# A four-layer graph network on one core: 1563 edge columns for 1568, uneven pieces, waits by group, and a histogram with half of its low digits on ScalarE

**Trace summary.** One profiled execution on the slowest core, in us unless ns is written; L12 is line 12 of the kernel. 1 busy time (PEld: TensorE's weight loads), 2 busy tenths in 40 slices (PEclk: granted clock), 3 DMA queues, 4 the chain that ended last, 5 costly groups with the idle time before them and its releaser, 6 DMA issues. The chain is left out here.

```text
span 13405.4 us, 94250 instructions
## 1 busy us (share of the span) xinstructions
PE 5140.7 (38%) x26901; PEld 3464.6 (26%) x26901; DVE 5114.0 (38%) x16881; ACT 2301.6 (17%) x6620; POOL 9729.5 (73%) x10218
## 2 busy tenths in 40 slices
PE   7766662466665000000044544655646511000002
PEld 5555552244443000000022323333323310000002
DVE  9866763466665232332301010010000052445543
ACT  1433331244442000000011111111111100000000
POOL 1777777777777777777677777777777767777775
PEclk6877776677876555555555555555555555555555
DMA  1222222122211122222111111111111151222222
GB/s 39 64 51 56 51 56 80 44 58 58 58 55 43 44 53 54 56 57 51 36 32 33 28 34 27 28 34 28 29 33 28 23 172 28 72 74 75 63 75 66
DMA packets 900941, 685.61 MB, mean 51 GB/s; under 512 B 672652, under 2 KB 830476, under 8 KB 889676
## 3 DMA queue, kind: packets, MB, share of 16 engines
q1 hardware_dynamic: 570780, 487.64, 12.0%
q0 software_dynamic: 326560, 191.43, 8.8%
q10 hardware_dynamic: 3088, 0.51, 0.0%
HBM read 373.74 MB, written 305.14 MB: 51 GB/s over the span
## 5 line engine op out<-in xcount | busy, mean ns | idle before, releaser
L600 POOL DMA_INDIRECT rec<-slot,place x1568 | 1510.9, 964 | 491.1 <-issue 473.5
L1385 POOL DMA_INDIRECT flow<-message,turn x1568 | 1502.7, 958 | 500.5 <-issue 478.1
L1054 POOL DMA_INDIRECT l1got<-table,far x1568 | 1498.2, 956 | 500.9 <-issue 500.9
L964 POOL DMA_INDIRECT got<-table,far x1568 | 1488.5, 949 | 496.2 <-issue 477.6
L1054 POOL DMA_INDIRECT l3got<-table,far x1568 | 1481.0, 945 | 499.9 <-issue 499.9
L1377 POOL DMA_INDIRECT comb<-table,far x1568 | 1480.6, 944 | 477.9 <-issue 477.9
L1150 PE MATMUL banks<-fix_diag,ones 128*128 128x512 f32 x4 | 4.2, 1142 | 4263.4 <-DVE fix_diag L1174 4263.4
L1410 DVE COPY message<-far 128x56 int32<-128x56 int32 x28 | 7.1, 255 | 3129.3 <-DMA flow<-message,turn 3129.2
L1456 PE MATMUL banks<-ident,comb 128*80 128x128 f32 x1568 | 404.1, 416 | 1840.7 <-DMA comb<-table,far 1840.7
L1150 PEld LDWEIGHTS banks<-fix_diag,ones 128*128 128x128 f32 x4 | 1.0, 310 | 4264.7 <-DVE fix_diag L1174 4264.7
L1456 PEld LDWEIGHTS banks<-ident,comb 128*80 128x80 f32 x1568 | 296.5, 207 | 1897.1 <-issue 1863.6
(11 more groups left out here) (319 smaller groups left out, 13296.9 us busy)
## 6 DMA issues: line engine op xcount, KB each, us to landing
sums<-l3out SPq DMA_DIRECT2D x28, 3808.0 KB, 11.4
rank0row<-lows SPq DMA_DIRECT2D x56, 896.0 KB
rank1row<-lows SPq DMA_DIRECT2D x56, 896.0 KB
sums<-l1out SPq DMA_DIRECT2D x28, 1120.0 KB, 4.5
spread<-zeros SPq DMA_DIRECT2D x126, 224.0 KB
came<-flow SPq DMA_DIRECT2D x14, 1904.0 KB, 12.0
rec<-slot,place POOLq DMA_INDIRECT x1568
got<-table,far POOLq DMA_INDIRECT x1568
```

The source lines that it names most:

```text
L600: pool.indirect_dma_start(rec, bass.IndirectOffsetOnAxis(ap=place[u][:, j:j + 1], axis=0), slots[u][:, j, :], None).then_inc(s_put[u], 16)
L964: pool.indirect_dma_start(got[i % 3][:, j, :], None, table0, bass.IndirectOffsetOnAxis(ap=far[0][:, i * CW + j:i * CW + j + 1], axis=0))\
L1054: pool.indirect_dma_start(self.gots[i % 2][:, j, :], None, self.table, bass.IndirectOffsetOnAxis(ap=far[self.k][:, i * CW + j:i * CW + j + ...
L1385: pool.indirect_dma_start(flow, bass.IndirectOffsetOnAxis(ap=turn[:, at:at + 1], axis=0), message[(i - 1) % 2][:, j, :], None).then_inc(s_ ...
```

**Old kernel.**

| | before |
|---|---|
| median of 3 runs | 13396.0 us |
| the profiled execution's own time, its span | 13407.23 us, 13405.4 us |
| GpSimd busy | 9729.5 us (73%) |
| TensorE busy | 5140.7 us (38%) |
| VectorE busy | 5114.0 us (38%) |
| ScalarE busy | 2301.6 us (17%) |
| DMA | 685.61 MB, mean 51 GB/s |

**Task.**

```
h = relu(layernorm(x)); x = x + relu([h, mean over dst of h[src]] @ W + b)          # layer 0
h = relu(layernorm(x)); x = x + attention(q[dst], k[src], v[src], 4 heads of 8)      # layer 1, softmax by dst
h = relu(layernorm(x)); x = x + mlp([sum over dst of mlp_f(h[dst], h[src], edge_attr),
                                     sum over src of mlp_b(h[src], h[dst], edge_attr)])  # layer 2
h = relu(layernorm(x)); x = x + mean over 4 heads of softmax-by-src sums of (h @ w)[dst]  # layer 3
```

**Patch.** The columns become NC = 1563 (200064 places), while tables of digits stay NT = 1568 wide and the last five columns hold the padding id. The pieces become 26 of 56 columns and three of 40, 36 and 31; semaphore totals and slices follow. In layer 2 the scatter of a piece waits for each group of four columns. In the softmax passes the expanded near rows go to PSUM instead of over their SBUF tile. The weight loads move from ScalarE's queue to SyncE's. In the first histogram VectorE makes B and only the first four columns' A of a group of eight; for the other four ScalarE makes sign(e - low + 0.5), counted in a bank of its own, and one matmul with a difference matrix turns those step counts into counts at the end.

```diff
-NC = 1568
+NC = -(-E // P)
+NT = 1568
...
-PC = NC // CW
+WIDTHS = [CW] * 26 + [40, 36, 31]
+PC = len(WIDTHS)
...
+            def make_first_half(self, dve, g):
+                u, n, at = g % self.depth, self.columns // GC, slice(g * self.columns, (g + 1) * self.columns)
+                digits = [of[:, at].rearrange("p (n c) -> p n c", c=GC).unsqueeze(2).to_broadcast([P, n, values, GC])
+                          for of, values in ((self.low, P), (self.high, NB))]
+                dve.tensor_tensor(self.B[u][:, :, :, :], digits[1], self.steps(n)[:, :, 0:NB, :], ALU.is_equal)
+                return dve.tensor_tensor(self.A[u][:, 0:1, :, :], digits[0][:, 0:1, :, :], self.steps(1), ALU.is_equal)
+
+            def count_halves(self, pe, g, bank, step, step_bank, last):
+                for j in range(self.columns):
+                    h, c = j // GC, j % GC
+                    left = step[:, c, :] if h else self.A[g % self.depth][:, 0, :, c]
+                    ins = pe.matmul((step_bank if h else bank)[:, 0:NB], left, self.B[g % self.depth][:, h, :, c],
+                                    start=g == 0 and c == 0, stop=last and h == 1 and c == GC - 1, skip_group_check=True)
+                return ins
...
                     @block.scalar
                     def _(act):
...
-                        load_weights(act)
-                        turned0.act(act)
-                        act.wait_ge(s_weights, weight_loads[0])
+                        act.wait_ge(s_level, 1)
+                        for g in range(HR):
+                            if g >= 3:
+                                act.wait_ge(s_hist, g - 2)
+                            for j in range(GC):
+                                ins = act.activation(step[g % 3][:, j, :], iof[:, :], ACT.Sign, bias=level[:, g, j:j + 1], scale=1.0)
+                            ins.then_inc(s_step, 1)
+                            if g == 8:
+                                turned0.act(act)
...
+                        dve.tensor_scalar(level[:, :, :], low[0][:, :].rearrange("p (g n c) -> p g n c", n=2, c=GC)[:, :, 1, :], -1.0, 0.5,
+                                          ALU.mult, ALU.add).then_inc(s_level, 1)
                         for g in range(HR):
                             if g >= 3:
                                 dve.wait_ge(s_hist, g - 2)
-                            hist0.make(dve, g).then_inc(s_hot, 1)
+                            hist0.make_first_half(dve, g).then_inc(s_hot, 1)
...
                     @block.tensor
                     def _(pe):
                         for g in range(HR):
                             pe.wait_ge(s_hot, g + 1)
-                            hist0.count(pe, g, psum[0], g == 0, g == HR - 1).then_inc(s_hist, 1)
+                            pe.wait_ge(s_step, g + 1)
+                            hist0.count_halves(pe, g, psum[0], step[g % 3], psum[1], g == HR - 1).then_inc(s_hist, 1)
...
+                        pe.wait_ge(s_stepped, 1)
+                        pe.matmul(psum[0][:, 0:NB], unstep[:, :], stepped[:, :], start=False, stop=True, skip_group_check=True).then_inc(s_unstep, 1)
...
                         if i >= 1:
-                            pool.wait_ge(s_out2, i * PG)
                             pool.wait_ge(s_ids, i)
-                            for j in range(CW):
-                                at = (i - 1) * CW + j
+                            for j in range(WIDTHS[i - 1]):
+                                at = piece(i - 1).start + j
+                                if j % GC == 0:
+                                    pool.wait_ge(s_out2, group(i - 1) + j // GC + 1)
                                 pool.indirect_dma_start(flow, bass.IndirectOffsetOnAxis(ap=turn[:, at:at + 1], axis=0),
                                                         message[(i - 1) % 2][:, j, :], None).then_inc(s_flow[(i - 1) % 2], 16)
...
+                self.near = banks[:, 4:8, :].rearrange("p b w -> p (b w)")[:, 0:CW * NW].rearrange("p (c w) -> p c w", w=NW)
...
-                        ins = dve.tensor_tensor_scan(nr[:, :, f], mask, nr[:, :, f], 0.0, ALU.mult, ALU.add)
+                        ins = dve.tensor_tensor_scan(nr[:, :, f], mask, loaded[:, :, f], 0.0, ALU.mult, ALU.add)
```

More of the change, by code:

```diff
@@ L27 @@
 HG = 8
-GR = NC // GC
+GR = NT // GC
 SC = 28
-SL = NC // SC
+SL = NT // SC
 SG = SC // GC
@@ L116, in gnn_kernel @@
         Hs = sb("Hs", [P, NBP, D], F32)
[L117 to L120, removed]
+        near = [sb(f"near{k}", [P, NT], I32) for k in range(2)]
+        far = [sb(f"far{k}", [P, NT], I32) for k in range(2)]
+        keep = [sb(f"keep{k}", [P, NT], BF16) for k in range(2)]
+        turn = sb("turn", [P, NT], I32)
         iof = sb("iof", [P, P], F32)
@@ L231, in node_tables @@
             link(dve.scalar_tensor_tensor(last[:, :], seed[k][:, :], -1.0, count[k][:, :], ALU.add, ALU.add))
-            link(dve.tensor_scalar(lasti[k][:, :], last[:, :], 0.0, None, ALU.max))
+            link(dve.tensor_scalar(lasti[k][:, :], last[:, :], 0.0, float(ER - 1), ALU.max, ALU.min))
             link(dve.tensor_scalar(first[:, :], seed[k][:, :], dump[:, 0:1], None, ALU.subtract))
@@ L434, in gnn_kernel @@
         with Scope() as c:
-            idso = [sb(f"idso{k}", [P, NC], I32, c) for k in range(2)]
-            low = [sb(f"low{k}", [P, NC], BF16, c) for k in range(2)]
-            high = [sb(f"high{k}", [P, NC], BF16, c) for k in range(2)]
+            idso = [sb(f"idso{k}", [P, NT], I32, c) for k in range(2)]
+            low = [sb(f"low{k}", [P, NT], BF16, c) for k in range(2)]
+            high = [sb(f"high{k}", [P, NT], BF16, c) for k in range(2)]
             hots0 = Hots("rank0", c, low[0], high[0], 4, GC, bank_steps(0))
@@ L454, in gnn_kernel @@
                 s_ids = [sem(f"s_ids{k}") for k in range(2)]
-                HR = NC // HG
+                HR = NT // HG
+                level = sb("level", [P, HR, GC], F32, c1)
+                step = [sb(f"step{u}", [P, GC, P], BF16, c1) for u in range(3)]
+                apart = sb("apart", [P, P], F32, c1)
+                near_step = sb("near_step", [P, P], F32, c1)
+                unstep = sb("unstep", [P, P], F32, c1)
+                stepped = sb("stepped", [P, NB], F32, c1)
+                s_level, s_step, s_unstep, s_stepped = (sem(n) for n in ("s_level", "s_step", "s_unstep", "s_stepped"))
                 with nc.Block() as block:
@@ L511, in _ @@
                         dve.memset(ones[:, :], 1.0)
+                        link(dve.tensor_scalar(apart[:, :], iof[:, :], iop[:, 0:1], None, ALU.subtract))
+                        for gap, side in ((0.0, None), (float(1 - P), ALU.add), (1.0, ALU.subtract)):
+                            to = near_step if side else unstep
+                            link(dve.tensor_scalar(to[:, :], apart[:, :], gap, 0.5, ALU.is_equal, ALU.mult))
+                            if side:
+                                link(dve.tensor_tensor(unstep[:, :], unstep[:, :], near_step[:, :], side))
                         dve.memset(eps[:, :], 1e-5)
@@ L552, in gnn_kernel, with columns, put_total @@
             ea_r = edge_attr.bitcast(I32)[EFULL * NC:E, :].unsqueeze(0)
-            ZP = NC // 14
+            ZP = -(-NC // 14)
+            def columns(s):
+                return min(SC, NC - s * SC)
+            def put_total(s):
+                return sum(16 * columns(i) for i in range(s % RECS, s + 1, RECS))
             with nc.Block() as block:
@@ L562, in _ @@
                         if s >= RECS:
[L563 to L566, removed]
+                            sp.wait_ge(s_put[u], put_total(s - RECS))
+                        at, m = slice(s * SC, s * SC + columns(s)), columns(s)
+                        sp.dma_start(slots[u][0:EVEN, 0:m, 2:RW], ea_v[0:EVEN, at, :]).then_inc(s_attr[u], 16)
+                        sp.dma_start(slots[u][EVEN:EFULL, 0:m, 2:RW], ea_v[EVEN:EFULL, at, :]).then_inc(s_attr[u], 16)
                         n = min(SC, max(EPART - s * SC, 0))
@@ L598, in _ @@
                             pool.wait_ge(rank0.pos, g + 1)
-                            for j in range(g % SG * GC, (g % SG + 1) * GC):
+                            for j in range(g % SG * GC, min((g % SG + 1) * GC, columns(s))):
                                 pool.indirect_dma_start(rec, bass.IndirectOffsetOnAxis(ap=place[u][:, j:j + 1], axis=0),
@@ L683, in dve_second @@
                 k, e = self.k, self.edge
-                link(dve.tensor_scalar(self.same[:, :], near[k][:, :], e[:, 0:1], None, ALU.is_equal))
+                link(dve.tensor_scalar(self.same[:, :], near[k][:, 0:NC], e[:, 0:1], None, ALU.is_equal))
                 link(dve.tensor_reduce(self.length[:, :], self.same[:, :], X, ALU.add))
@@ L696, in piece, with landed, in_slot @@
         def piece(i):
-            return slice(i * CW, (i + 1) * CW)
+            return slice(sum(WIDTHS[:i]), sum(WIDTHS[:i + 1]))
+        def landed(i, ring):
```

(89 more changed lines are left out.)

170 lines of the change are left out of this document (90 added, 80 removed).

**Estimate beforehand.** The prediction took GpSimd's indirect DMA issues, one per column of 128 edges in six passes, as the bound. Its terms, 38 + 22 + 26 + 36 = 122 us less, gave 13274 us, range 13240 to 13318.

**Outcome.** The edit saved 0.62% of the run time.

| | before | after |
|---|---|---|
| median, four runs each, beside one another | 13399.31 us | 13312.58 us (13311.53 to 13313.44) |
| ratio of the two | | 0.9938, 95% interval 0.992 to 0.9955 |
| the profiled execution's span | 13405.4 us | 13309.7 us |

A forecast was written before the change was run, and what follows sets the result against it.

The forecast's parts named there:

- Five columns fewer in each of six passes: GpSimd's six indirect DMA passes: 30 issues fewer at about 1.27 us each, 38 us, all on the path.
- The scatter's waits: Message scatter: waiting by groups of four columns and a shorter last piece win all 22 us of waiting for ScalarE.
- The rival: Message scatter: a wait ahead of every fourth scatter breaks the issue rhythm by 0.4 us, 391 times, about 13430 us; slower 0.02.
- The tails: After the last gathers: 16 us less in the last pass, 7 in the other softmax pass, 3 in the first gather pass.
- The histogram: First block: 0.87 us per group of eight columns instead of 1.08, 41 us less, 5 spent on extra steps: 36 us.
- a doubt: First histogram: should ScalarE need its full 0.28 us each, nothing is gained there and the time is near 13315 us.

**Why the prediction came out 39 us too low, though inside its range.**

**The main cause** of the 87 us is what I had named: GpSimd's queue of indirect DMAs is the path, and it became shorter. Busy and idle together, GpSimd spent 82 us less in its six passes of indirect DMAs and 27 us less in the waits behind them, and began its second block 15 us later, of 96 us between the two profiled executions. Five columns fewer in each of six passes are 30 issues at 1.26 us, forecast as 38 us. With the 1568 columns put back alone the kernel was 0.0031 of its time slower, 41 us, of which 4.7 us lay in the longer last piece; between two traces of one chip that differ in the columns and the histogram the six passes differ by 37.8 us. This step held.

**The scatter's waits.** I forecast that waiting for groups of four columns instead of a whole piece would win all 22 us of waiting for ScalarE. GpSimd's busy and idle time in that scatter fell from 2003.2 to 1974.7 us, 28.5 us, of which five columns are 6.3: 22 us. That held. With piece waits and even pieces put back it needed 17.3 us more; the wait behind the last piece depends on the lengths as well. The rival, that 391 waits would break the rhythm of the issues, did not happen: busy time and issue gap are 1.26 us a column with the waits by group and with the waits by piece.

**The tails.** I forecast 26 us behind the last gathers of three passes, for a last piece of 31 columns instead of 56. The two softmax passes' waits fell from 72.8 to 51.8 us, 21 us, and the first gather pass's from 14.5 to 12.0: 23.5 us. Layer 2's scatter has such a tail too, for which I had no term; it fell from 13.0 to 9.6 us. The 132 scans took 15.12 us (forecast 15) for 21.82. That held.

**The histogram is the step that failed.** I forecast 36 us less in the first block, by a period of 0.87 us for a group of eight columns, with 0.7 us of ScalarE's for its four columns, because two ScalarE instructions of 128 columns stood 0.17 us apart in the trace. Those two were Relu without a bias tensor. The new Sign takes its threshold as a bias tensor, and each takes 0.385 us and starts 0.29 us after the last: four make 1.17 us, longer than the 1.08 us that VectorE alone had needed, and ScalarE became the bound. In a run whose first half had Sign without the bias the instruction took 0.293 us and the period fell to 0.81 us, VectorE's own; with an unchanging bias tensor it was 1.17 us again. With VectorE doing the whole histogram GpSimd's first work came at 229.2 us instead of 252.5. So ScalarE's half costs 23 us where I had a gain of 36: 17 us by the longer period, the rest in the transposes and in the steps around the loop.

The trace before could have told it:

```profile
L1432 ACT ACTIVATE hid<-banks,b1c 128x512 f32<-128x512 f32 x392 | 269.3, 687 | 442.0 <-PE banks L1462 441.9
L341 ACT ACTIVATE rank0tied<-banks 128x512 bf16<-128x512 f32 x392 | 234.0, 597 | 1064.6 <-PE banks L362 1063.9 <-PE banks L378 0.6
L869 ACT ACTIVATE n_turned<-banks 128x256 f32<-128x256 f32 x24 | 9.2, 383 | 101.6 <-PE banks L839 101.6
L859 ACT ACTIVATE n_hid<-banks,b1nc 128x256 f32<-128x256 f32 x1 | 0.5, 473 | 1.3 <-PE banks L820 1.3
```

There a Relu of 512 columns with a bias tensor took 687 ns and one without 597, and copies of 256 columns 383 ns beside a Relu with a bias of 473 ns: 90 ns at both sizes. I did price a doubt, that ScalarE would need its full 0.28 us each, the histogram would gain nothing and the time would be near 13315 us. The start-to-start time came out like that, but for another reason: the instructions overlap, and the bias makes each of them longer. And that the time came out there is luck: the first block became 15 us longer, and a gain of 15 us that I had not counted made up for it. The Trainium skill, ScalarE: Activation LUTs, under "What ACT_TABLE_LOAD costs", has the same price: about 93 ns for each pointer operand of [128,1], and 93 ns of overlap between instructions in a row. The traces agree, with 92 ns between 0.293 and 0.385 us and a start every 0.29 us.

**Two gains that I did not count** gave back 23 us of the 59 between 36 won and 23 lost. Without them the time would have been near 13336 us, outside the range, so it is by luck that it lies inside. The weight loads moved from ScalarE's queue to SyncE's, so that ScalarE could take the transposed digits at once; VectorE's wait there fell from 11.8 to 3.7 us in the run with the histogram undone, 8 us. The trace points to the weight loads for that; they were not moved back alone. And in layer 1 the near rows went to PSUM. Before, VectorE multiplied two SBUF operands for 2.02 us in every piece, and the indirect DMA whose issue began during it took mostly 1.63 us in one piece and 1.13 in the next, instead of 0.94:

```profile
4581.27 2.02 DVE L1252 TENSOR_TENSOR l1near<-l1near,l1got 128x1792 f32<-128x1792 f32 x1 [60.10 <-DMA l1got<-table,far]
4582.47 1.63 POOL L1054 DMA_INDIRECT l1got<-table,far  x1 [0.30 <-issue]
```

With those rows put back in SBUF alone the pass's issues were busy for 15.2 us more and the ratio to the kernel before rose by 0.0010, 13 us, which alone would be inside its interval. The prediction had no term for that edit: it changes what VectorE reads, and VectorE is not on the path, but it shortens the issues of the engine that is.

The sum as measured: 38 for the columns, 22 for the waits, 23.5 for the tails, 15 for the PSUM operand, and 15 lost in the first block (23 for ScalarE's half less 8 for the weights). That is 84 us, of 87 in the medians and 96 between the two profiled executions. Between these two GpSimd's rows hold 11 us more: 3.4 in the wait behind layer 2's scatter, 1.1 in a wait ahead of its backward fix, 3 more in layer 1, where two issues of the kernel before took 2.79 us, and 4 in the other passes.

**What to carry to other kernels.**

Price an instruction by a row that has the same operands, not only the same engine and size: a bias tensor cost 90 ns of ScalarE's time here, and with 128 columns that is a third on top of the instruction. When work is moved to a helper engine, add up its new period first; a helper that is slower than what it relieves takes over the bound. And where GpSimd issues DMAs back to back, look at its longest issues: they can point to a VectorE instruction with two SBUF operands, and moving one operand to PSUM took the hold-up away here, and VectorE's multiply kept its 2.02 us.

**What the runs showed of the hardware that was not expected.**

The Trainium skill, SBUF — State Buffer, "Who interferes with whom", says that a VectorE instruction with two SBUF inputs contends with a GpSimd instruction that reads SBUF. The traces agree for the issue of an indirect DMA, whose offsets lie in SBUF: 1.67 us beside the multiply of two SBUF tensors, 0.94 us beside the same multiply with one operand in PSUM. That it is the read of the offsets which waits was not tried apart. What the held issues share is their end. In the run with the near rows back in SBUF one that began 1.2 us into the multiply took 1.67 us, one that began 1.7 us into it 1.14, and one of the kernel before that began 0.05 us behind its start 2.79; each ended 0.8 us behind the end of the multiply. One that had begun 0.08 us ahead of the multiply took 0.94 us and was not held up.

TensorE's granted clock made no difference to the histogram. Two stretches of the changed kernel, and behind them the first of these in the kernel before (length, then PE, PEld, DVE, ACT and POOL busy, granted clock, DMA):

```profile
60.00:100.00 40.00, 30.23 (x277) 23.41 (x277) 30.95 (x70) 40.00 (x139) 0.00 (x0) 1.00 0.01 1
150.00:200.00 50.00, 37.92 (x344) 29.23 (x344) 38.53 (x87) 50.00 (x173) 0.00 (x0) 1.00 0.01 1
```

```profile
60.00:100.00 40.00, 33.36 (x298) 24.93 (x299) 40.00 (x75) 0.00 (x0) 0.00 (x0) 0.50 0.00 1
```

The granted clock is 1.00 here, the level of 2.4 GHz, and was 0.50, that of 1.2 GHz, in the same stretches before, with TensorE then a little busier (33.36 us of 40 for 30.23). Eight matmuls in a row took 0.90 us in the kernel before at a clock of 1.00 (up to 40 us) and of 0.50 alike. Why the clock stayed up this time was not tried.
